# Issuing the loads of the second layer's weights and masks ahead of those of the first layer's projection weights

## What was changed

The five loads of `ld_2` are issued behind `b1c` and ahead of `l1wq`, where before they came behind `l1wo`. Nothing else is changed: the same loads in the same queue, the same semaphores and waits, the same steps on the engines.

```diff
             sp.dma_start(b1c[:, :], a["b1c"]).then_inc(ld_f, 16)
+            sp.dma_start(l2w[:, :, :], a["l2w"]).then_inc(ld_2, 16)
+            sp.dma_start(l2bqk[:, :], a["l2bqk"]).then_inc(ld_2, 16)
+            sp.dma_start(l2bv[:, :], a["l2bv"].partition_broadcast(SC)).then_inc(ld_2, 16)
+            sp.dma_start(mask4_f[:, :, :], a["mask2"]).then_inc(ld_2, 16)
+            sp.dma_start(mask4T_f[:, :], a["mask2T"]).then_inc(ld_2, 16)
             sp.dma_start(l1wq, a["l1wq"]).then_inc(ld_1, 16)
...
             sp.dma_start(l1wo[:, :, :], a["l1wo"]).then_inc(ld_1o, 16)
-            sp.dma_start(l2w[:, :, :], a["l2w"]).then_inc(ld_2, 16)
-            sp.dma_start(l2bqk[:, :], a["l2bqk"]).then_inc(ld_2, 16)
-            sp.dma_start(l2bv[:, :], a["l2bv"].partition_broadcast(SC)).then_inc(ld_2, 16)
-            sp.dma_start(mask4_f[:, :, :], a["mask2"]).then_inc(ld_2, 16)
-            sp.dma_start(mask4T_f[:, :], a["mask2T"]).then_inc(ld_2, 16)
             sp.dma_start(ln_w[:, :, :], a["ln_w"]).then_inc(ld_3, 16)
```

## The program it belongs to

```python
x = x + _L0_xattn_ref(_layernorm(x), ctx, ctx, mask0, fc_w, fc_b)      # 16 heads of 8, masked, 77 context rows
x = x + _L0_ffn_ref(_layernorm(x), W1, b1, W2, b2)                     # ternary weights
x = x + _L1_xattn_ref(_layernorm(x), ctx, ctx, Wq, bq, Wk, bk, Wv, bv, Wo, bo)   # 16 heads of 64
x = x + _L1_ffn_ref(_layernorm(x), gate_w, up_w, down_w, s_in, s_in_down)        # block-quantised weights
x = x + _L2_xattn_ref(_layernorm(x), ctx, ctx, mask2, Wq, bq, ..., Wp, bp)       # uses l2w, l2bqk, l2bv, mask2
x = x + _L2_ffn_ref(...)    # 4 layers of attention and mixture of experts: most of the time
x = x + _L3_xattn_ref(...); x = x + _L3_ffn_ref(...)
```

## Where the time went without the edit

| | before |
|---|---|
| time, median of 3 runs | 721.45 us (719.92 to 722.83) |
| the profiled execution's own time | 722.61 us |
| its span, slowest core | 720.5 us |
| spans of the eight cores | 714.7 to 720.5 us |
| mean granted TensorE clock of the cores | 0.955 to 0.969 |
| TensorE busy | 629.3 us (87%) |
| VectorE busy | 525.3 us (73%) |
| ScalarE busy | 337.6 us (47%) |
| GpSimd busy | 276.5 us (38%) |
| DMA queue of the loads | 14.1% of 16 engines' span |

### Its profile

One profiled execution on the slowest core, in us unless ns is written; L12 is line 12 of the kernel. 1 busy time (PEld: TensorE's weight loads), 2 busy tenths in 40 slices (PEclk: granted clock), 3 DMA queues, 4 the chain that ended last, 5 costly groups with the idle time before them and its releaser, 6 DMA issues. The chain is left out here.

```text
span 720.5 us, 16053 instructions; the slowest of 8 cores (714.7 to 720.5 us)
## 1 busy us (share of the span) xinstructions
PE 629.3 (87%) x5873; PEld 533.4 (74%) x5878; DVE 525.3 (73%) x1432; ACT 337.6 (47%) x741; POOL 276.5 (38%) x387
## 2 busy tenths in 40 slices
PE   4598798469888889999999889999999999798878
PEld 2497675237767787779899778989987779556768
DVE  4357866967887798988589998866999645864543
ACT  2134365014546555775445676663566532453321
POOL 5255622221565326756104667630346410441000
PEclk9799999799999999999999999999999999789979
DMA  7400000002050000000051000003200005600320
GB/s 204 119 0 2 0 2 1 0 0 96 2 176 30 26 1 15 16 1 31 2 159 44 15 14 2 2 31 104 74 28 27 2 31 145 206 1 2 108 68 5
DMA packets 13286, 32.31 MB, mean 45 GB/s; under 512 B 2917, under 2 KB 6143, under 8 KB 13082
## 3 DMA queue, kind: packets, MB, share of 16 engines
q1 hardware_dynamic: 13210, 31.28, 14.1%
HBM read 31.21 MB, written 0.07 MB: 43 GB/s over the span
## 5 line engine op out<-in xcount | busy, mean ns | idle before, releaser
L1974 ACT ACTIVATE probs_block<-psum 128x512 f32<-128x512 f32 x136 | 79.1, 598 | 68.7 <-PE psum L1605 61.5
L2497 DVE TENSOR_REDUCE negmax<-psum 128x2 f32<-128x1024 f32 (+3 forms) x104 | 87.1, 847 | 21.4 <-PE psum L1578 9.0
L1240 POOL TENSOR_TENSOR q_shift<-ident,negmax 64x256 fp32r<-64x256 f32 x104 | 66.8, 643 | 78.3 <-issue 36.9
L1227 POOL TENSOR_TENSOR rot_sin<-rot_sin,rope 128x256 f32<-128x256 f32 x80 | 62.3, 778 | 72.7 <-DVE rot_sin L2470 71.5
L1630 PE MATMUL psum<-v_ones,probs_block 128*64 128x65 f32 x2176 | 75.0, 224 | 3.5 <-ACT probs_block L1974 2.9
L1630 PEld LDWEIGHTS psum<-v_ones,probs_block 128*64 128x64 f32 x2176 | 68.0, 138 | 13.4 <-ACT probs_block L1974 5.9
L2485 DVE TENSOR_TENSOR q_parts<-rot_cos,q_parts 64x256 fp32r<-64x256 f32 (+1 forms) x112 | 63.8, 570 | 7.9 <-ACT q_parts L1966 5.7
L1228 POOL TENSOR_TENSOR rot_cos<-rot_cos,rot_sin 128x256 f32<-128x256 f32 (+1 forms) x88 | 66.0, 750 | 6.9
L1568 PE MATMUL psum<-k_high,q_parts 128*128 128x512 f32 (+3 forms) x208 | 56.5, 355 | 13.2 <-DVE negmax L2497 10.4
L1605 PE MATMUL psum<-q_shift,k_low 128*128 128x512 f32 x136 | 57.8, 425 | 3.7 <-POOL q_shift L1240 3.4
L1598 PE MATMUL psum<-q_parts,k_high 128*128 128x512 f32 x136 | 59.7, 439 | 0.6 <-ACT probs_block L1974 0.3
(11 more groups left out here) (385 smaller groups left out, 1583.7 us busy)
## 6 DMA issues: line engine op xcount, KB each, us to landing
stream<-in_expert_w SPq DMA_DIRECT2D x32, 384.0 KB, 3.7
stream<-in_expert_w SPq DMA_DIRECT2D x8, 768.0 KB, 6.3
aw<-in_attn_w SPq DMA_DIRECT2D x16, 224.0 KB, 2.5
wo_sb<-in_wo SPq DMA_DIRECT2D x4, 512.0 KB, 3.4
rope<-in_rope SPq DMA_DIRECT2D x1, 1024.0 KB, 6.2
nv_space<-in_nvw SPq DMA_DIRECT2D x1, 768.0 KB, 11.1
work<-in_l1wq SPq DMA_DIRECT2D x1, 512.0 KB
work<-in_l1wk SPq DMA_DIRECT2D x1, 512.0 KB
```

The costliest lines, as they stand in the source:

```text
L1227: link(pool.tensor_tensor(to_s, to_s, angle, ALU.mult))
L1240: ins = pool.tensor_tensor(q_shift[HD:P, g, :, cols], ident[mine, mine].unsqueeze(1).broadcast_to([HD, HPG, HD]), negmax[mine, i % 3, :].u ...
L1974: nc.scalar.activation(probs_block[:, b % PBUFS, :], bank[2 + b % SBUFS], ACT.Exp).then_inc(block_exp, 1)
L2497: nc.vector.tensor_reduce(negmax[:, i % 3, 2 * pair:2 * pair + 2], scores, AX.X, ALU.max, negate=True).then_inc(max_done, 1)
```

## Forecast, written ahead of the run

The prediction took the first 27 us to be bound by a load, not an engine. The wait's 7.5 us plus the clock's 2 us made 9.5 us, giving 712 us, range 709 to 716.

## Measured

Faster: a run takes 1.1% less time than it did.

| | before | changed |
|---|---|---|
| median beside each other, first series | 720.68 us (4 runs) | 712.63 us (4 runs, 712.31 to 713.37) |
| ratio, 95% interval | | 0.9886 (0.9859 to 0.9913) |
| median, second series | 722.08 us (25 runs) | 712.11 us (5 runs, 710.98 to 713.50) |
| ratio, 95% interval | | 0.9863 (0.9840 to 0.9887) |
| profiled execution's own time | 722.61 us | 712.33 us |

By the two ratios the kernel became faster by 8 to 10 us, 1.1 to 1.4%. All gains against the kernel before are one minus the ratio, times its median.

What follows compares the result with a forecast made beforehand.

Steps and rivals of the forecast that it cites:

- The whole wait of 7.5 us goes, and TensorE starts as much earlier: At the second layer's masks: VectorE's wait until 24.6 us vanishes, 7.5 us gained, and TensorE starts as much earlier.
- The last mask lands by 12 to 15 us: On the load queue: 3.2 MB less ahead at 248 to 322 GB/s lands the last mask before VectorE asks.
- The clock stays up, and 2 of 3 us of that are kept: TensorE, 27 to 33 us: 6 us of work at clock 0.50 take about 3; 2 us of the gain counted.
- What moves back, the projection weights and the quantised weights, costs nothing: Both move back 604 KB, about 2 to 3 us; VectorE's first read of the quantised weights, at 26 us, should not wait.
- The gain reaches the end: Behind the prologue everything follows the engines, so the early gain of 9.5 us should reach the kernel's end.
- The throttle could take the clock back later, 722 us: Over 629 us of TensorE: mean clock lower by 0.015 costs 10 us, so not faster; within 0.05, slower 0.01.
- the sum: Total predicted gain: 7.5 us from VectorE's wait plus 2 us from TensorE's clock, 9.5 us.

## Afterwards

### Why the prediction was right

The main cause, shown from both sides: before, VectorE and ScalarE stood in front of a group of loads that was issued behind 4.2 MB of others but that two early steps of their order asked for, VectorE for 7.5 us and ScalarE for 9.4 us, and TensorE had no work until VectorE went on. Taking that wait away by loading sooner gave 8 to 10 us (ratios 0.9886 and 0.9863), and taking it away by asking later, with the loads left in their old order, gave 9.5 us (712.33 us against 721.60 us). Of the 9.0 us that the cores have gained in the mean when the first attention's output is added to x, 6.8 are the wait and 2.2 are TensorE's clock, which no longer falls in it.

Point by point, on the forecast of 712 us:

- *The whole wait of 7.5 us goes, and TensorE starts as much earlier.* Right: on the slowest cores of the two traces the mask step went from 24.60 to 17.02 us and TensorE's transpose from 26.81 to 19.23 us, 7.58 us each. As a mean over all cores it was 6.8 us, since the very first mask lands up to 3 us apart on the changed kernel's cores (read at 6.1 to 8.9 us), and a core that gets it late is now late at the second layer's masks, where before the landing of these set the time.
- *The last mask lands by 12 to 15 us.* Only bounded: ScalarE, whose copy waits for all five loads of the group, read the weights without a wait at 14.7 us on two cores and at 15.2 us on the slowest one, so the mask was there by then; how much sooner no trace shows. The way it was worked out, bytes divided by the queue's rate, was used once more with the group issued half way, behind the quantised weights, and missed there by 2 us: forecast for 21.5 us, the mask landed at 23.6 us in the mean. VectorE asks at 17.0 us in the changed kernel, so the change had margin enough for such a miss; that is room to spare and not an exact forecast.
- *The clock stays up, and 2 of 3 us of that are kept.* Right, by the size too: 2.2 us over all cores, 2.7 us on the slowest. With the clock held up by filler matmuls and the wait left in place the stretch from the maxima to x took 17.55 us, in the changed kernel 17.56 us, before 19.78 us. The granted clock from 27 to 33 us was 0.50 before and 1.00 in both of the others. At the end the clock held up alone took 2.2 us off the mean span of the cores (717.4 to 715.2 us), while the time of the slowest core, 720.76 us against 722.08 us, does not tell the gain from nothing. The Trainium skill, TensorE: Matmul & The Clock Gate, section "What's actually happening", says that a gate passes half of the clock's pulses when the array has been idle and all of them when it has been busy, 1.2 and 2.4 GHz; the traces agree, with granted clocks of 0.50 in the kernel before and 1.00 in the changed one, where a score matmul follows the last by 0.22 and 0.12 us.
- *What moves back, the projection weights and the quantised weights, costs nothing.* Right: the reduction of the quantised weights started 10.26 us sooner, at 25.36 us, with no idle time before it, and no engine waits for either group in the changed kernel's trace. The waits for loads that are left there are those for the very first mask (6.3 us) and, as before, short ones of ScalarE: for later weights (1.8 and 1.6 us, before 1.7 and 1.7 us) and 0.2 us for the context. The output weights of the first layer, 512 KB, moved back as well, which the prediction did not say, and nothing waits for them either.
- *The gain reaches the end.* Right: 9.0 us at 37 us of the kernel, 8.2 us (6.3 to 10.2) and 9.9 us (8.2 to 11.6) at its end in the two series. The mean span of the cores fell by 10.3 us, from 717.4 us over 24 executions to 707.1 us over 5. That is about one microsecond more than at 37 us; the point at 37 us comes from one execution of each kernel, and the difference is not explained.
- *The throttle could take the clock back later, 722 us.* It did not: the mean granted clock by core was 0.955 to 0.969 before and 0.966 to 0.976 in the changed kernel.

What the prediction missed is that two engines were held by the group. It named VectorE alone and had TensorE wait for nothing else, though ScalarE's wait for the same group, 9.4 us, stood in the trace of the kernel before. With only the masks loaded early the kernel took 718.18 us, 3.7 us less than before and 6 us more than with the full change, because ScalarE waited until 23.5 to 27.2 us for the second layer's weights and kept the maxima from TensorE. That the sum came out in spite of this is luck in part: the change moves both parts of the group, and a prediction for the masks alone by the same argument would have been wrong by 6 us.

### What to carry to other kernels

Look in the list of waits for an engine that stands before a load, find the step in its order that asks for it, and then look in the same list for every other engine that waits for the same group of loads. Here ScalarE's 9.4 us stood there above VectorE's 7.5 us; while both end at the same landing the second seems to cost nothing, and it comes to light when only the first is removed. Such a wait can be removed from either side, by issuing the load sooner or by letting an early reader come later, and a gap of TensorE can also cost slow matmuls behind it, here 2.2 us on top of 7. For where a load lands, trust a landing in a trace more than bytes over rate.

### What the runs showed of the hardware

When a load can be read does not follow from the bytes ahead of it. In the kernel before, VectorE's wait for the last mask ended at 24.60 us. The loads issued up to and with this mask are 4.80 MB. The stretches of that kernel (from:to in us, length, busy time of the five engines, granted clock, DMA share, GB/s) give more:

```profile
0.00:8.00 8.00, 0.00 (x0) 0.00 (x0) 1.28 (x6) 3.98 (x4) 5.64 (x23) 1.00 0.52 133
...
19.00:24.60 5.60, 0.00 (x0) 0.00 (x0) 0.00 (x1) 0.00 (x1) 0.00 (x0) 0.83 0.99 269
```

Between these two the queue moved 248 GB/s from 8 to 16 us and 322 GB/s from 16 to 19 us. Together that is 1.06 + 1.98 + 0.97 + 1.51 = 5.5 MB, so 0.7 MB of the loads issued behind the mask had moved already. At 269 GB/s that is 2.7 us, an estimate of how much too soon bytes over rate would have put this landing. Whether later loads overtook the mask, or the mask was there for a while before VectorE was released, no trace read here shows. The Trainium skill, DMA: Bandwidth & Descriptors, section "Why a DMA increments its semaphore by 16 and not by 1", says that a transfer is spread over the largest number of engines up to 16 that divides its outer sizes. For a load of 77 rows, as that of the last mask, this would be 11 of the 16, an estimate by that rule; no run here shows the share of each engine.

TensorE's clock was lower behind 2.55 us without work, on core 7 of the kernel with only the masks loaded early: it was granted 1.00 from 20 to 25 us and 0.50 from 26 to 29 us, and a score matmul took 0.41 us there and 0.28 us at full clock.

The first loads land up to 3 us apart on the cores of one execution: VectorE's first read of a loaded mask was at 6.09 to 8.91 us by core in the changed kernel.
